# First attention layer: heads in pairs on the two partition halves, scores as 64-row matmuls, one head after the other

**Profile.** One profiled execution on the slowest core, in us unless ns is written; L12 is line 12 of the kernel. 1 busy time (PEld: TensorE's weight loads), 2 busy tenths in 40 slices (PEclk: granted clock), 3 DMA queues, 4 the chain that ended last, 5 costly groups with the idle time before them and its releaser, 6 DMA issues. The chain is left out here.

```text
span 3743.0 us, 65284 instructions
## 1 busy us (share of the span) xinstructions
PE 3520.5 (94%) x22656; PEld 3088.2 (83%) x22656; DVE 2233.3 (60%) x3810; ACT 2027.5 (54%) x3921; POOL 993.7 (27%) x820
## 2 busy tenths in 40 slices
PE   6999999999899899999999999979999999999999
PEld 4888788788788788878878878868888898988888
DVE  3687588487478568658748748853444434444342
ACT  2688488388488568758848848842221222212211
POOL 1234144134233323413413423330110101101100
PEclk8999999999999999999999999999999999999999
DMA  6111211301210311121131131021211212111101
GB/s 261 55 35 46 91 39 38 107 30 35 91 52 30 103 41 35 49 94 35 40 103 34 31 100 42 24 102 35 68 46 57 69 34 68 51 63 62 52 23 34
DMA packets 83097, 224.85 MB, mean 60 GB/s; under 512 B 6592, under 2 KB 39488, under 8 KB 80960
## 3 DMA queue, kind: packets, MB, share of 16 engines
q1 hardware_dynamic: 82752, 220.38, 17.6%
HBM read 176.31 MB, written 44.04 MB: 59 GB/s over the span
## 5 line engine op out<-in xcount | busy, mean ns | idle before, releaser
L922 POOL TENSOR_SCALAR probs<-probs,inverse 128x1024 f32<-128x1024 f32 x512 | 577.5, 1128 | 1307.0 <-DVE inverse L851 1303.9
L750 ACT ACTIVATE probs<-slot,neg_max 128x1024 f32<-128x1024 f32 x512 | 571.1, 1115 | 447.9 <-DVE neg_max L845 443.5
L855 DVE TENSOR_TENSOR pt_lo<-turn,pt_hi 128x512 fp32r<-128x512 f32 x1024 | 691.5, 685 | 92.2 <-ACT pt_hi L756 89.2
L640 PE MATMUL turn<-tables,probs 128*128 128x128 f32 x4096 | 629.5, 276 | 39.4 <-DVE pt_lo L855 38.7
L845 DVE TENSOR_REDUCE neg_max<-slot 128x1 f32<-128x1024 f32 x512 | 622.8, 1216 | 28.2 <-PE slot L397 14.3
L756 ACT ACTIVATE pt_hi<-turn 128x512 fp32r<-128x512 f32 x1024 | 590.1, 592 | 28.1 <-PE turn L640 18.5
L640 PEld LDWEIGHTS turn<-tables,probs 128*128 128x128 f32 x4096 | 470.3, 140 | 162.3 <-DVE pt_lo L855 77.2
L655 PE MATMUL mix<-pt_hi,vt 128*128 128x256 f32 x2048 | 494.7, 323 | 0.2 <-DVE pt_lo L855 0.2
L628 PE MATMUL slot<-k_hi,q_st 128*128 128x512 f32 x1024 | 429.5, 419 | 59.2 <-ACT probs L750 29.8
L655 PE MATMUL mix<-pt_lo,vt 128*128 128x256 f32 x2048 | 410.2, 282 | 0.0
L629 PE MATMUL slot<-k_lo,q_st 128*128 128x512 f32 x1024 | 405.1, 396 | 0.0
(11 more groups left out here) (135 smaller groups left out, 6973.1 us busy)
## 6 DMA issues: line engine op xcount, KB each, us to landing
x_in<-x SPq DMA_DIRECT2D x120, 512.0 KB, 3.7
w_qk<-w_split_dram SPq DMA_DIRECT2D x64, 512.0 KB, 3.6
w_vo<-w_split_dram SPq DMA_DIRECT2D x64, 512.0 KB, 4.9
probs<-x SPq DMA_DIRECT2D x32, 512.0 KB, 4.3
x<-probs SPq DMA_DIRECT2D x32, 512.0 KB, 5.9
y<-x SPq DMA_DIRECT2D x32, 512.0 KB, 4.1
out<-y SPq DMA_DIRECT2D x32, 512.0 KB, 2.9
w_split_dram<-w_split SPq DMA_DIRECT2D x4, 2048.0 KB, 11.0
```

What stands on the lines that cost most here:

```text
L640: mm = nc.tensor.transpose(turn[:, a % 2, jj, t * P:(t + 1) * P], probs[:, (TILES * u + t) % TILES_KEPT, (2 * a + jj) * P:(2 * a + jj + 1) ...
L750: nc.scalar.activation(probs[:, k, :], slot[:, r.slot(("S", u, t)), :], ACT.Exp, bias=neg_max[:, k:k + 1], accum_out=total[:, k:k + 1]).th ...
L855: nc.vector.tensor_tensor(pt_lo[:, a], turn[:, a % 2], f(pt_hi[:, a]), ALU.subtract).then_inc(turn_lo, 1)
L922: nc.gpsimd.tensor_scalar(probs[:, k, :], probs[:, k, :], inverse[:, k:k + 1], 1.0, ALU.mult, ALU.mult).then_inc(probs_ready, 1)
```

**Starting point.**

| | value |
|---|---|
| time, median of 3 runs | 3737.74 us (3731.87 to 3745.61) |
| the profiled execution: time / span | 3744.86 / 3743.0 us |
| busy over the span: PE, DVE, ACT, POOL | 94%, 60%, 54%, 27% |
| stretch 470 to 830 us (first layer): PE / DVE / ACT / POOL busy | 339.95 / 258.31 / 265.08 / 125.09 us |
| the same stretch: matmuls run, granted clock | 2250, 1.00 |
| transposes: `turn` L640 | x4096 |
| `pt_hi` on ACT, L756 | x1024, mean 592 ns |
| exponential on ACT, L750 | x512, mean 1115 ns |
| score matmuls L628 and L629 | x1024 each, means 419 and 396 ns |
| projection matmuls L395, L396, L397 (256 columns) | x1024 each, means 293, 281, 281 ns |

**Reference program.**

```python
qkv = jnp.einsum('dc,bchw->bdhw', qkv_w, n).reshape(B, N_HEAD, 3 * hd, H, W)
q, k, v = jnp.split(qkv, 3, axis=2)
scale = 1.0 / jnp.sqrt(jnp.float32(C))
attn = jnp.einsum('bnchw,bncyx->bnhwyx', q, k) * scale
attn = jax.nn.softmax(attn.reshape(B, N_HEAD, H, W, H * W), axis=-1)
o = jnp.einsum('bnhwyx,bncyx->bnchw', attn, v).reshape(B, C, H, W)
o = jnp.einsum('dc,bchw->bdhw', out_w, o) + out_b[None, :, None, None]
return o + x
```

**Modification.** Two heads form a pair, one in partitions 0 to 63 and the other in 64 to 127 of `q_hi`, `q_lo`, `k_hi`, `k_lo`. The weights are laid out for it in the stage that splits them. A projection now gives 512 columns of q or of k for both heads, and its split takes one ScalarE and one VectorE instruction over 128 partitions; `k_hi` is no longer copied. Scores take three matmuls of 64 rows per 512 keys, six per tile: six of the first head, then six of the second, each head behind its own wait. A step is one tile of each head, 32 steps for an image. PSUM is divided anew: two banks for each head's tile, two for `turn`, one for `mix`, one for projections; V uses four banks, and each output block has its own pair of banks. The order of work within a step changes with it: both tiles first, then three `turn`/`mix` groups, a projection in some of the steps, the fourth group. The rest (the second layer, the norm, the number of transposes, of `mix`, V and output matmuls) is as it was.

```diff
+        def of_head(g, h):
+
+            return raw[:, g % 2, h].rearrange("p (k a d) -> p a k d", k=KT, a=2)
+
+        def in_pairs(g, h, part):
+
+
+            pair = both[:, g % 2, 2 * (h // 2):2 * (h // 2) + 2, part]
+            return pair.rearrange("p a (k e d) -> p a k e d", k=KT, e=2)[:, :, :, h % 2]
+
...
-                nc.scalar.activation(both[:, g % 2, :, 0, :], raw[:, g % 2], ACT.Copy).then_inc(hi_done, 1)
+                if g >= PAIR_GROUPS:
+                    nc.scalar.activation(both[:, g % 2, :, 0, :], raw[:, g % 2], ACT.Copy).then_inc(hi_done, 1)
+                    return
+                for h in range(4):
+                    done = nc.scalar.activation(in_pairs(g, h, 0), of_head(g, h), ACT.Copy)
+                done.then_inc(hi_done, 1)
...
-        U = HEADS * UNITS
...
+        STEPS = PAIRS * JT
         LAG = 2
         BEHIND = 3
+        BANKS = TURNS * STEPS
+        KEPT = 6
+        ITEMS = 4 * PAIRS + 2
...
+        ps = ctx.enter_context(nc.psum_tensor("banks", [P, 8, HALF], F32))
+        TURN, MIX, PROJ = 4, 6, 7
+        V_BANKS = (PROJ, MIX, TURN, TURN + 1)
...
+        PROJ_STEPS = (2, 3, 5, 6)
+        STATS_AT, MEANS_AT, VARS_AT, COEF_AT, NORM_AT, NEXT_AT = 4, 23, 24, 24, 25, 30
+
+        def items_at(i, last):
+
+            g, t = i // JT, i % JT
+            if i >= NEXT_AT:
+                return [] if last else [(PAIRS, i - NEXT_AT)]
+            if g + 1 < PAIRS and t in PROJ_STEPS:
+                return [(g + 1, PROJ_STEPS.index(t))]
...
-            def project_qk(r, b, h, i):
-
-                item = ("QK", h, i)
-                cols = slice(i * QU, (i + 1) * QU)
-                at = r.slot(item) if h else i % 2
...
+            def project(b, g, n):
+
+                which = K_SLOT if n < 2 else Q_SLOT
+                if n % 2 == 0:
+                    pe.wait_ge(qk_loaded[which], b * (16 * PAIRS) + 16 * (g + 1))
...
-                def scores(u, t):
...
-                    for half in range(2):
-                        cols = slice(half * HALF, (half + 1) * HALF)
-                        out = slot[:, r.slot(("S", u, t)), cols]
-                        nc.tensor.matmul(out, q_st[:, h % 2, at:at + P], k_hi[:, h % 2, cols], start=True, stop=False)
-                        mm = nc.tensor.matmul(out, q_st[:, h % 2, at:at + P], k_lo[:, h % 2, cols],
-                                              start=False, stop=True)
...
+                def scores(i):
+
+                    g, t = i // JT, i % JT
+                    qs = slice(t * P, (t + 1) * P)
+                    if t == 0:
+                        pe.wait_ge(proj_read, b * ITEMS + (item_number(g, 3) + 1))
+                    for e, own in enumerate((slice(0, HD), slice(HD, P))):
+                        if i > 0:
+                            pe.wait_ge(exp_done, b * (2 * STEPS) + (2 * i - 1 + e))
+                        elif not (isinstance(b, int) and b == 0):
+                            pe.wait_ge(out_added, b * KT - 3 + e)
+                        for half in range(2):
+                            cols = slice(half * HALF, (half + 1) * HALF)
+                            terms = ((q_hi, k_hi), (q_hi, k_lo), (q_lo, k_hi))
+                            for n, (q, k) in enumerate(terms):
+                                mm = nc.tensor.matmul(ps[:, 2 * e + half], q[own, g % 2, qs], k[own, g % 2, cols],
+                                                      start=(n == 0), stop=(n == 2))
+                        mm.then_inc(s_full, 1)
...
-                        if s < U and a % 2 == 0:
-                            scores(s, a // 2)
-                        if s < U and a == 1 and parts:
-                            project_qk(r, b, *parts[0])
...
+                def turn_and_mix(c, a):
+                    turn_item(c, a)
+                    if TURNS * c + a >= BEHIND:
+                        mix_item(TURNS * c + a - BEHIND)
...
+                scores(0)
+                project_v(range(0, 4))
+                scores(1)
+                project_v(range(4, JT))
+                for i in range(LAG, STEPS + LAG):
+                    c = i - LAG
+                    if i < STEPS:
+                        scores(i)
+                    turn_and_mix(c, 0)
+                    turn_and_mix(c, 1)
+                    turn_and_mix(c, 2)
+                    for g, n in items_at(i, last):
+                        item(g, n)
+                    if i == MEANS_AT:
+                        group_stats(MEANS_ITEM, norm.mean_matmul)
+                    if i == VARS_AT:
...
-                nc.scalar.activation(q_st[0:HD, h % 2, cols], slot[0:HD, at, 0:QU], ACT.Copy, scale=SCALE
-                                     ).then_inc(q_hi_ready, 1)
-                nc.scalar.activation(k_hi[HD:P, h % 2, cols], slot[HD:P, at, 0:QU], ACT.Copy).then_inc(act_released, 1)
-
-            def k_hi_again(r, b, h, i):
-
-                cols = slice(i * QU, (i + 1) * QU)
-                act.wait_ge(act_released, r.act_done(b, ("QK", h, i)) if h else i + 1)
-                nc.scalar.activation(k_hi[0:HD, h % 2, cols], f(k_hi[HD:P, h % 2, cols]), ACT.Copy).then_inc(k_hi_twice, 1)
...
+            def item_hi(b, g, n):
+                number = item_number(g, n)
+                act.wait_ge(proj_full, b * ITEMS + (number + 1))
+                out, scale = (k_hi, 1.0) if n < 2 else (q_hi, SCALE)
+                nc.scalar.activation(out[:, g % 2, cols_of(n)], ps[:, PROJ], ACT.Copy, scale=scale).then_inc(proj_hi, 1)
...
+                for i in range(LAG):
+                    exponentials(i, 0)
+                    exponentials(i, 1)
+                    for v in range(4 * i, 4 * i + 4):
+                        v_his(v)
+                for i in range(LAG, STEPS + LAG):
+                    c = i - LAG
+                    turn_his(c, 0)
+                    turn_his(c, 1)
+                    if i < STEPS:
+                        exponentials(i, 0)
+                        exponentials(i, 1)
+                    turn_his(c, 2)
+                    if c >= 1:
+                        sides(c - 1)
+                    for g, n in items_at(i, last):
+                        item_hi(b, g, n)
...
-                nc.vector.scalar_tensor_tensor(q_st[HD:P, h % 2, cols], slot[0:HD, at, 0:QU], SCALE,
-                                               f(q_st[0:HD, h % 2, cols]), ALU.mult, ALU.subtract)
-                dve.wait_ge(act_released, r.act_done(b, ("QK", h, i)) if h else i + 1)
-                nc.vector.tensor_tensor(k_lo[0:HD, h % 2, cols], slot[HD:P, at, 0:QU], f(k_hi[HD:P, h % 2, cols]),
-                                        ALU.subtract).then_inc(dve_released, 1)
...
+            def item_lo(b, g, n):
+                number = item_number(g, n)
+
+                done = b * (4 * PAIRS) + (number + 1 - (2 if number > VARS_ITEM else 0))
+                dve.wait_ge(proj_hi, done)
+                cols = cols_of(n)
+                if n < 2:
+                    mm = nc.vector.tensor_tensor(k_lo[:, g % 2, cols], ps[:, PROJ], f(k_hi[:, g % 2, cols]), ALU.subtract)
+                else:
+                    mm = nc.vector.scalar_tensor_tensor(q_lo[:, g % 2, cols], ps[:, PROJ], SCALE, f(q_hi[:, g % 2, cols]),
+                                                        ALU.mult, ALU.subtract)
+                mm.then_inc(proj_read, 1)
...
+                for i in range(LAG):
+                    maxima(i, 0)
+                    maxima(i, 1)
+                    inverses(i)
+                    for v in range(4 * i, 4 * i + 4):
+                        v_los(v)
+                for i in range(LAG, STEPS + LAG):
+                    c = i - LAG
+                    if i < STEPS:
+                        maxima(i, 0)
+                    turn_los(c, 0)
+                    if i < STEPS:
+                        maxima(i, 1)
+                    turn_los(c, 1)
+                    if i < STEPS:
+                        inverses(i)
+                    turn_los(c, 2)
+                    for g, n in items_at(i, last):
+                        item_lo(b, g, n)
+                    if i == MEANS_AT:
+                        dve.wait_ge(proj_full, b * ITEMS + (MEANS_ITEM + 1))
+                        norm.after_means(dve, b + 1, ps[:, PROJ, 0:KT], proj_read, b * ITEMS + (MEANS_ITEM + 1))
+                    if i == VARS_AT:
```

More of the change, by code:

```diff
@@ L455, in attend_heads, with item_number, cols_of @@
         mix_added = sem("mix_added")
[L456 to L486, removed]
+        half_hi = sem("half_hi")
+        half_lo = sem("half_lo")
+        out_full = sem("out_full")
+        out_added = sem("out_added")
+        PROJ_STEPS = (2, 3, 5, 6)
[6 more added lines that the diff above has]
+                return [(g + 1, PROJ_STEPS.index(t))]
+            return []
+        def item_number(g, n):
+            if g == 0:
+                return n
+            return PRE + 4 * (g - 1) + n + (2 if g == PAIRS else 0)
```

(138 more changed lines are left out.)

415 lines of the change are left out of this document (134 added, 281 removed).

**Predicted.** TensorE was taken to bound the first layer: 240 us of added score work, less 50 of overlap, less some 30 of recovered gaps, gave about 160 us more, so 3895 us, 8 times in 10 between 3740 and 3985.

**After the run.** Slower: a run takes 21.7% more time than it did.

The changed kernel takes 4551.38 us (median of 4 runs, 4537.13 to 4556.01), the kernel before 3735.93 us beside it: a ratio of 1.217 (95% interval 1.213 to 1.221). It is 815 us slower.

A forecast was written before the change was run, and what follows sets the result against it.

The forecast's parts named there:

- the extra score matmuls: First layer, TensorE: 12 score matmuls of 512 columns a step instead of 8, 0.94 us a step, about 240 us.
- gaps move rather than go: Steps without a projection: two tiles (2.8 us) precede the first transposes; the fourth group waits for the second's low part.
- took 30 us off: Recovered gaps: the sum subtracts some 30 us for them from the added score work.
- step lengths: First layer: 7.7 us without a projection, 9.4 with; 16 and 14 of them add about 20 us an image.
- one distance between matmuls, 0.24 us: First layer, TensorE: a 512-column matmul costs 0.24 us from start to start, a 256-column one 0.12 us.
- The overlap of the two halves: Score matmuls: array halves overlap only where the heads meet, at best 0.2 us a step, 50 us in all.
- Projections cost no more columns: First-layer projections: no columns moved; half as many matmuls, each twice as long.
- The way to the other side: Costlier waits and splits elsewhere, nearly all gaps removed, more overlap: near 3680 us; faster by over 0.5% had chance 0.13.

The follow-up runs named there:

- the best run here: Changed kernel with the mix bank read before the exponentials, projections partly halved over successive steps, and projections between second and third transpose groups: 3881.28 us, 1.040.

**Why the prediction was wrong.**

The prediction said 3895 us (3740 to 3985), slower by 160 us; measured were 4551 us, slower by 815. The direction was right, but hardly for the reason given: the extra score matmuls, its main term, cost an estimated 70 us, so the right direction was in good part luck. The size was missed fivefold, and the prediction failed in these steps.

**The main cause of the outcome, not priced.** The prediction said that gaps move rather than go, and the sum gave them no cost, but took 30 us off (its step lengths, some 20 us more an image, come to the same 160). It followed the chain transposes, high part, low part, and did not follow the bank that `mix` writes. The new layout of PSUM gives `mix` one bank where it had two, and ScalarE's order puts two exponentials before the read of it. TensorE waited 420.6 us for that read, up to 2.7 us at a time, and its clock fell behind these pauses. With the read placed before the exponentials, and `mix` two groups behind the transposes instead of three so that its result is there to be read, the kernel took 4035 us instead of 4551: 516 of the 815 us. The old kernel with one bank and its old order took only 140 us more, so the bank alone does not make it; with it comes the new order, in which two exponentials stand before the read instead of one. The bank has to be waited for, whichever columns are free: by the Trainium skill (PSUM — Partial Sum Buffer, PSUM bank collisions raise a hardware error) two engines must not use one bank in the same partitions at the same time; no run here shows what would happen.

**The clock, taken as constant.** The prediction used one distance between matmuls, 0.24 us. After a pause of 2.57 us the next ones stood 0.43 us apart, and the granted clock in the first layer fell from 1.00 to 0.85. With the earlier read the first layer had 29 pauses of over 2 us instead of 139 and 143 us at the lower clock instead of 843; TensorE's busy time for the same matmuls was 244 us less and the clock 0.97. The pauses of at most 1.5 us that the old kernel got with one bank left the clock at 1.00. That the fall to 0.85 follows the long pauses and not the 64-row matmuls is shown by the run with the earlier read, which kept all of these matmuls and lost most of the pauses.

**The overlap of the two halves, sized too small.** The prediction said one matmul in twelve could overlap, where the heads meet, and priced the scores at 240 - 50 = 190 us more. The trace of the kernel with the earlier read shows a step's scores at full clock, up to the next transposes:

```profile
543.21 0.50 PE L665 MATMUL banks<-k_hi,q_hi 64*128 64x512 f32 x1
543.55 0.39 PE L665 MATMUL banks<-k_lo,q_hi 64*128 64x512 f32 x1
543.78 0.39 PE L665 MATMUL banks<-k_hi,q_lo 64*128 64x512 f32 x1
543.79 0.62 PE L665 MATMUL banks<-k_hi,q_hi 64*128 64x512 f32 x2
544.12 0.51 PE L665 MATMUL banks<-k_lo,q_hi 64*128 64x512 f32 x2
544.35 0.52 PE L665 MATMUL banks<-k_hi,q_lo 64*128 64x512 f32 x2
544.58 0.39 PE L665 MATMUL banks<-k_hi,q_hi 64*128 64x512 f32 x1
544.82 0.38 PE L665 MATMUL banks<-k_lo,q_hi 64*128 64x512 f32 x1
545.04 0.39 PE L665 MATMUL banks<-k_hi,q_lo 64*128 64x512 f32 x1
545.37 0.65 PE L704 MATMUL banks<-tables,probs 128*128 128x128 f32 x4
```

Three alone, three times two, three alone: nine places, not eleven. This block takes 545.37 - 543.21 = 2.16 us, and about six in ten look like it; in the others less overlaps and the block takes some 2.49 us (533.34 to 535.83). The mean of the 239 blocks at full clock is 2.31 us. Before, four score matmuls took 0.93 us from the first (546.69) to the transposes behind them (547.62), or 1.03 where the first had to wait for its slot; the mean of 507 such blocks is 1.02 us, so 2.04 us for eight. The difference of 0.27 us in 256 steps is an estimate of 70 us, less than half of the 190. That two matmuls on different halves overlap at all agrees with the Trainium skill (TensorE: Matmul & The Clock Gate, Part 3, packing small matmuls).

**The step lengths, right only without the pauses.** The prediction argued 7.7 us for a step without a projection and 9.4 with one. In the changed kernel they took 10.8 and 11.8 us (medians, by the starts of their scores); with the earlier read 7.8 and 9.6. The mechanism that it named, too little work between groups of transposes that wait for their splits, is thus real: moving the projections between the second and third group, after halving some, brought the kernel from 4008 to 3881 us. Spreading the projections alone gave 27 us, VectorE's low part before its maximum 42 us, and the second exponential behind the third split cost 16 us.

**Projections cost no more columns: right.** Matmuls of 512 columns for a projection start 0.23 us apart in the changed kernel at full clock (719.76, 719.99, 720.23), twice the 0.12 us of the 256-column ones.

**The way to the other side** asked that the halves overlap more than at their border, which came true, and that the new order remove nearly all gaps, which nothing did: the best run here, three edits on the change, was still 1.04 times the kernel before. Of its 145 us the scores may be about 70, as estimated above. The lower clock may be about 65: the first layer has 147 us at it instead of 17, and half of the difference is lost. TensorE's idle time is 25 us more (3878.4 - 3631.4 = 247 against 3743.0 - 3520.5 = 222 us). No run takes these three apart.

**What to carry to other kernels.**

When a change divides PSUM anew, list for each bank who reads it and what stands before that read on the reader's own queue; here a single bank cost 140 us with one exponential before the read, and with two the waits for it alone came to 420.6 us. A pause can cost twice, as those of up to 2.7 us here took TensorE's clock with them, so look at the granted clock of the stretch right behind each pause before pricing the work there. Try independent matmuls between the groups that wait for other engines: the same projections one group earlier were worth 127 us.

**What the runs showed of the hardware.**

- Six 64-row matmuls on one half of the array followed by six on the other did not run one after the other: in the block above the second head's first three share the places of the first head's last three, though each head's six stand together in the program. With the two heads' matmuls in turn the block takes 1.60 us instead of 2.31; the kernel gained 264 us by it with the long pauses and 72 us without them.
- Coming back from 64-row matmuls costs about 0.1 us: from the last score to the transposes it is 0.33 us (545.04, 545.37) and never under 0.31 in the kernel with the earlier read, against 0.23 to 0.24 us in nine of ten blocks of the kernel before. On the way in there are 0.34 us from the first to the second (543.21, 543.55) in every block; the kernel before has 0.23 there, but also 0.34 where the first had to wait (551.16, 551.50), so not all of this need be the change to 64 rows. The Trainium skill (TensorEngine Tiling (Array Packing), Key Properties) says that a change of tiling mode drains the engine; these rows agree.
- Pauses of 1.0 us in nearly every unit (232 us in all, at most 1.5) left the granted clock at 1.00; pauses of up to 2.7 us brought it to 0.85 in the mean, with stretches at 0.50 to 0.57 behind them.
